# One-hots in batches of three: destination one-hots of three steps and source one-hots of three strips made at once, in a graph network kernel

## The chip, the cores and the metric

The kernel runs on one core of one Trainium2 chip. The metric is the device time of one launch in microseconds (us), read as the median of repeated runs. The engines are called PE (TensorE, matrix products; PEld is its weight load), DVE (VectorE), ACT (ScalarE), POOL (GpSimd) and SP (SyncE, which only issues transfers).

## The reference, cut to what matters

```python
def _gin_conv(x, src, dst, edge_attr, w1, b1, bn_w, bn_b, w2, b2, ew, eb):
    edge_emb = edge_attr @ ew.T + eb
    n = x.shape[0]                                                    # 3125 nodes, 128 features
    agg_x = jax.ops.segment_sum(x[src], dst, num_segments=n) + x      # 103125 edges, sorted by dst
    agg_e = jax.ops.segment_sum(edge_emb, dst, num_segments=n) + eb
    h = jnp.concatenate([agg_x, agg_e], axis=1)
    h = h @ w1.T + b1
    mean = jnp.mean(h, axis=0)
    var = jnp.mean((h - mean) ** 2, axis=0)
    h = (h - mean) * jax.lax.rsqrt(var + BN_EPS) * bn_w + bn_b
    h = jax.nn.relu(h)
    return h @ w2.T + b2

h = jnp.maximum(_layernorm(x, axis=-1), 0.0)
for l in range(5):
    h = _gin_conv(h, src, dst, edge_attr, W1[l], B1[l], BNW[l], BNB[l], W2[l], B2[l], EW[l], EB[l])
    if l < 4:
        h = jax.nn.relu(h)
return x + h
```

## The kernel before, in words

The kernel first builds the whole adjacency matrix on the chip: `adj` holds, for 25 tiles of 128 source nodes, the number of edges into each destination column. After that every layer's gather and segment sum is a dense product with `adj`. The change lies wholly in the building block; the five layers that follow (from 236 us of the span on) are untouched.

The 3150 columns of `adj` are built in 175 **strips** of 18 columns, each strip in six groups of three columns. For a strip, DVE writes one-hot rows of the source node of up to 128 edges per group: `lo_oh` (source modulo 128, 6 x 128 elements) and `a_oh` (source tile and column in the group, 6 x 76 elements), both bf16, in `one_hots` (helper line L488). PE multiplies them group by group (`counts`, L852), adds the self loops with a product of the identity (L860), and ACT copies the finished strip from PSUM into `adj` (L1002). `PAIR` strips share one call of `one_hots`, and the results lie in `SLOTS` = 2 buffers: batch n may be written only when the last strip of batch n-2 is counted (`s_cnt`).

Beside the strips run 74 **steps** that sum the edge attributes by destination. In a step DVE writes a destination one-hot of 11 rows of edges x 40 columns in fp32 (`dst_one_hots`, L669), and PE multiplies it into the sums (`attr_step`, L883). Steps 0 to 5 come before strip 0; then strip u is followed by step u+6 (`LEAD` = 6), up to strip 67. A step's one-hot lies in one of `DST_SLOTS` = 2 buffers.

A group can have more edges than 128. For each of seven chunks (25 strips) the two fullest groups get an extra **overflow** batch of 2 tiles, at the strips `OV_AT`. An overflow batch takes one of the same two one-hot slots as a whole batch. POOL adds its counts to `adj` (`add_overflow`, L625).

The order of the rest is written out by hand by strip number: keys of the edges (`keys`, L693 to L698, at strips 3, 18, 20, ... 30), picking the overfull groups at strip 32, the layer norm of x on ACT (squares at strips 20 to 32, L1052; then a square root, L1056; then at strip 34 three DVE operations from L798 on), POOL's part of the normalised x (L614), and a check of the input (`CHECK_AT` = 74, POOL line L655). From strip 68 on PE also carries the first layer's aggregation: 150 pairs of products (L494) spread over 106 strips (`agg0_steps`), one or two pairs after each strip's counts.

Every wait is on a semaphore, and each engine executes its own list in order. All buffers are carved from memory that the layers use later; POOL's indirect transfers have a descriptor memory of its own, 16384 bytes of every partition by default.

Of the kernel before, what the change touches and what calls it, by code (L numbers as in the profile page):

```python
# [4 lines left out]
P = 128  # L5
N_NODES, D = 3125, 128
N_EDGES, EDGE_F = 103125, 16
HID = 2 * D
# [8 lines left out]
SG = 6  # L17
# [5 lines left out]
CW = COLS // CHUNKS  # L23
# [5 lines left out]
AP = AW + 1  # L29
SLOTS = 2  # L30
DST_SLOTS = 2
CNT_BANKS = 3

# [62 lines left out]
PICK_AT, OV_KEYS_AT, CHECK_AT = 32, 45, 74  # L96
PAIR = 2
OV_AT = (56, 60, 74, 98, 124, 148, 170)
SPARE_ROWS, LO_AT = 6, 2250
# [99 lines left out]
def gin_program(nc, x, first, dst_lin, pair_lin, order, dst_win, src, dst, attr, consts, wpack, mpack, out, rest_dram, starts, picks):  # L199
    assert COLS % CHUNKS == 0 and CW % SC == 0 and CHUNKS % 2 == 1 and UNITS % 2 == 1  # L200
    assert SG * AW <= 512 and PAD_TILES % BATCH == 0 and TILES * P >= N_EDGES and STEPS * RUN <= TILES
    with ExitStack() as whole:
# [105 lines left out]
        with ExitStack() as ctx:  # L308
# [12 lines left out]
            ones = sb(ctx, "ones", [P, 1], F32)  # L321
            mt0 = sb(ctx, "edge_weights_f0", [SK, HID], F32)
            top = sb(ctx, "largest_excess", [CHUNKS, 8], F32)
# [3 lines left out]
            pick_j, pick_col, pick_i = picked[:, 0, :], picked[:, 1, :], picked[:, 2, :]  # L327

            h1_words = h1[:, 0, :].bitcast(BF16)

# [11 lines left out]
            carve = carver()  # L342
            lo_oh = [carve(PAIR * SG * P), h1[:, 1, LO_AT:LO_AT + PAIR * SG * P // 2].bitcast(BF16)]
            a_oh = [carve(PAIR * SG * AP) for _ in range(SLOTS)]
            key_lo = carve(KEYS * 2).rearrange("p (g t) -> p g t", t=2)
            uw0, row0 = lo_oh[0][:, 0:2 * HID].bitcast(F32), lo_oh[0][:, 2 * HID:2 * HID + 8 * D].bitcast(F32).rearrange("p (n f) -> p n f", n=4)
            ab0, ub0 = a_oh[0][:, 0:8].bitcast(F32), a_oh[0][:, 8:12].bitcast(F32)

            sums = agg0[0:REC, 0:CW]  # L350
            at = CW
            dst_oh = agg0[:, at:at + DST_SLOTS * RUN * DW].rearrange("p (b x) -> p b x", b=DST_SLOTS)
            at += DST_SLOTS * RUN * DW
# [3 lines left out]
            assert at + DW <= 4 * CW and LO_AT >= 5 * CW  # L357
            at = LO_AT + PAIR * SG * P // 2
            ov_st = agg0[:, at:at + OV * AW // 2].bitcast(BF16)
# [149 lines left out]
            with nc.Block() as block:  # L509
# [150 lines left out]
                def _(dve):  # L660
                    V = nc.vector
                    steps = Steps(dve, s_chain)

                    def dst_one_hots(i):

                        if i >= DST_SLOTS:
                            dve.wait_ge(s_step, i - DST_SLOTS + 1)
                        k, t = i // 3, (i % 3) * RUN
                        V.tensor_tensor(dst_oh[:, i % DST_SLOTS, :].rearrange("p (q w) -> p q w", q=RUN),  # L669
                                        iota_d.unsqueeze(1).to_broadcast([P, RUN, DW]),  # L670
                                        rel_d[:, k, t:t + RUN].unsqueeze(2).to_broadcast([P, RUN, DW]),
                                        ALU.is_equal).then_inc(s_doh, 1)
# [84 lines left out]
                    dst_one_hots(0)  # L757
                    dst_one_hots(1)
                    block_starts(0)
                    block_starts(1)  # L760
                    for i in range(2, LEAD):
                        dst_one_hots(i)
                        rows_before(i)
# [4 lines left out]
                    row_indices(2, BLOCKS)  # L768
                    for u in range(STRIPS):
                        for c in range(CHUNKS):  # L770
# [53 lines left out]
                def _(pe):  # L824
# [39 lines left out]
                    def attr_step(i):  # L864

                        pe.wait_ge(s_doh, i + 1)
                        k = i // 3
# [3 lines left out]
                        for q in range(RUN):  # L871
                            t = (i % 3) * RUN + q
                            c0 = window_of(i, q)
                            for c in range(CHUNKS):
                                a, b = max(c0, c * CW), min(c0 + DW, (c + 1) * CW)
                                if a >= b:
                                    continue
                                opens = c not in begun
                                if opens:
                                    begun.add(c)  # L880
                                    if c >= 2:
                                        pe.wait_ge(s_sums, c - 1)
                                last = nc.tensor.matmul(att_ps[c % 2][0:REC, a - c * CW:b - c * CW],  # L883
                                                        attr_i[:, k, t * REC:(t + 1) * REC],
                                                        dst_oh[:, i % DST_SLOTS, q * DW + a - c0:q * DW + b - c0],
                                                        start=opens, stop=True, skip_group_check=True)
# [70 lines left out]
                def _(act):  # L957
# [32 lines left out]
                    for u in range(STRIPS):  # L990
# [35 lines left out]
                        if u == CHECK_AT:  # L1026
                            act.wait_ge(s_doh, STEPS)
                            act.wait_ge(s_step, STEPS)
# [746 lines left out]
```

## Time and profile before

| what | value |
|---|---|
| median of 3 runs | 633.62 us (633.28 to 634.35) |
| profiled execution, first to last instruction (span) | 632.5 us |
| mean granted TensorE clock, share of full | 0.993 |
| PE busy | 594.6 us (94%) |
| DVE busy | 330.2 us (52%) |
| ACT busy | 252.7 us (40%) |
| POOL busy | 64.8 us (10%) |

The trace gives the profiled execution's own time as its span of 632.5 us; the median of the runs is 1.1 us longer, which is what lies around the first and the last instruction together with the scatter of the runs. Shares over the whole span mix two stages: the building of `adj` (0 to 236 us), in which DVE, PE and ACT all work, and the layers, in which PE is busy nearly without a break. So the rows further down are taken by stage.

### The profile page before, as it was taken

What the parts mean: (1) busy time and instruction counts of PE and PEld (TensorE: products, weight loads), DVE (VectorE), ACT (ScalarE), POOL (GpSimd) and SP (SyncE); (2) the same over time, 40 slices, a digit from 0 to 9 for tenths busy, and PEclk for the clock granted to TensorE, in tenths of its full rate; (3) what the DMA queues carried; (4) which work ended last, traced back from release to release, by engine and by line L of the source; (5) the groups of instructions that cost most, each with busy time, mean ns of one, the idle gap of its engine ahead of it and who ended that gap; (6) DMA issues with size and microseconds to landing.
All of it is one profiled execution on the core that took longest, in us unless ns stands there. A gap on an engine that the chain in (4) does not pass through costs nothing.

```text
span 632.5 us, 13074 instructions
## 1 busy us (share of the span) xinstructions
PE 594.6 (94%) x5565; PEld 368.8 (58%) x5565; DVE 330.2 (52%) x688; ACT 252.7 (40%) x552; POOL 64.8 (10%) x68
## 2 busy tenths in 40 slices
PE   6789798989999989999999999999999999999996
PEld 5677687755566644744447644448544458444456
DVE  6999989979999946612214521116411118201124
ACT  0378967757666615502114311116111117011223
POOL 5650115411100000000000000000000000000004
PEclk9899999999999999999999999999999999999999
DMA  4990000000000000100000100000100000100024
GB/s 149 326 298 7 3 4 29 7 5 5 5 5 1 6 4 3 34 1 1 1 1 2 34 1 1 1 1 2 35 1 1 1 1 1 34 2 1 1 60 145
DMA packets 13321, 19.23 MB, mean 30 GB/s; under 512 B 2263, under 2 KB 7397, under 8 KB 13251
## 3 DMA queue, kind: packets, MB, share of 16 engines
q1 hardware_dynamic: 12099, 16.00, 8.3%
q0 software_dynamic: 1152, 2.20, 1.4%
q8 instruction: 56, 0.92, 0.6%
q14 instruction: 14, 0.11, 0.1%
HBM read 16.26 MB, written 1.60 MB: 28 GB/s over the span
## 4 chain that ended last, share of the span: by engine, by line
PE 57%; DMA 1%; DVE 1%; POOL 1%; ACT 1%; issue 0%; POOLq 0%; SPq 0%; DVEq 0%
PE bank L1399 41%; PE bank L1460 7%; PE bank L1435 6%; PE bank L1430 2%; DMA h_pieces<-x 1%; POOL h_pieces L1591 1%; DVE bn_stats L1615 1%; ACT h L1533 1%; PE bank L257 0%; DVE bn_small L1621 0%; PE bank L283 0%; ACT bn_small L1529 0%; POOLq L1354 0%; SPq L1373 0%; DVE bn_small L1626 0%
## 5 line engine op out<-in xcount | busy, mean ns | idle before, releaser
L1399 PE MATMUL bank<-adj,h_pieces 128*128 128x504 bf16 (+1 forms) x1372 | 263.5, 351 | 0.0
L1399 PEld LDWEIGHTS bank<-adj,h_pieces 128*128 128x128 f16 x1372 | 123.0, 97 | 141.4 <-issue 10.2
L1615 DVE BATCH_NORM_STATS2 bn_stats<-bank 128x6 f32<-128x504 f32 (+1 forms) x70 | 42.7, 627 | 221.1 <-PE bank L1435 220.6
L1002 ACT ACTIVATE adj<-bank 128x450 bf16<-128x450 f32 x175 | 95.0, 549 | 56.8 <-PE bank L860 53.6
L1514 ACT ACTIVATE h<-bank 128x504 f32<-128x504 f32 (+1 forms) x28 | 15.2, 544 | 226.5 <-PE bank L1399 226.5
L488 DVE TENSOR_TENSOR h<-iota_lo,h 128x1536 bf16<-128x1536 bf16 (+2 forms) x95 | 86.8, 914 | 10.0 <-PE bank L860 7.7
L494 PE MATMUL bank<-adj,h_pieces 128*128 128x450 bf16 x343 | 82.6, 352 | 1.1 <-POOL adj L625 1.1
L883 PE MATMUL bank<-h,adj 128*17 128x40 f32 (+11 forms) x1752 | 75.8, 202 | 7.7 <-DVE h L669 5.5
L852 PE MATMUL bank<-h 128*128 128x75 bf16 x1064 | 68.1, 199 | 15.7 <-DVE h L488 14.4
L852 PEld LDWEIGHTS bank<-h 128*128 128x128 bf16 x1064 | 55.0, 98 | 44.5 <-DVE h L488 22.9
L883 PEld LDWEIGHTS bank<-h,adj 128*17 128x17 f32 x1752 | 65.7, 101 | 12.7 <-DVE h L669 10.3
L1435 PE MATMUL bank<-h,weights 128*128 128x504 f32 (+1 forms) x140 | 60.5, 543 | 0.0
L1460 PE MATMUL bank<-weights,h 128*128 128x128 f32 (+1 forms) x500 | 57.7, 276 | 2.8 <-ACT h L1533 2.8
L1460 PEld LDWEIGHTS bank<-weights,h 128*128 128x128 f32 (+1 forms) x500 | 55.9, 189 | 4.1 <-issue 2.8
L488 DVE TENSOR_TENSOR h<-iota_a,key_a 128x912 bf16<-128x912 bf16 (+2 forms) x95 | 57.6, 606 | 0.0
L669 DVE TENSOR_TENSOR h<-h,adj 128x440 f32<-128x440 f32 x74 | 49.4, 680 | 3.7 <-PE bank L883 2.7
L1591 POOL TENSOR_TENSOR h_pieces<-h_pieces,weights 128x512 f32<-128x512 f32 (+1 forms) x7 | 6.7, 992 | 384.5 <-DMA h_pieces<-x 384.5
L1519 ACT ACTIVATE h<-bank,weights 128x504 f32<-128x504 f32 x45 | 30.7, 682 | 36.9 <-DVE bn_stats L1615 36.3
L1435 PEld LDWEIGHTS bank<-h,weights 128*128 128x128 f32 x140 | 25.8, 190 | 18.2 <-issue 14.4
L494 PEld LDWEIGHTS bank<-adj,h_pieces 128*128 128x128 f16 x343 | 25.9, 96 | 14.7 <-POOL adj L625 1.5
L860 PE MATMUL bank<-ident 128*128 128x18 bf16 x197 | 31.1, 175 | 0.0
L1533 ACT ACTIVATE h<-h,bn_small 128x512 f32<-128x512 f32 (+1 forms) x35 | 26.1, 799 | 4.6 <-DVE bn_small L1629 4.1
(163 smaller groups left out, 383.2 us busy)
## 6 DMA issues: line engine op xcount, KB each, us to landing
adj<-attr SPq DMA_DIRECT2D x1, 2524.5 KB
adj<-attr SPq DMA_DIRECT2D x1, 1963.5 KB, 14.7
weights<-wpack SPq DMA_DIRECT2D x5, 323.0 KB, 2.9
out<-h SPq DMA_DIRECT2D x6, 256.0 KB
adj<-attr SPq DMA_DIRECT2D x1, 1402.5 KB, 5.9
adj<-attr SPq DMA_DIRECT2D x2, 561.0 KB, 5.2
h<-mpack SPq DMA_DIRECT2D x5, 179.0 KB, 2.3
adj<-order SPq DMA_DIRECT2D x2, 202.0 KB, 2.5
```

Of the source, the lines that this page charges most:

```text
L488: return nc.vector.tensor_tensor(out.rearrange("p (j c t) -> p j c t", j=j, t=2), pairs.unsqueeze(1).to_broadcast([P, j, n // 2, 2]), key. ...
L494: last = nc.tensor.matmul(bank[:, 0:CW], hp[:, k, s, :], adj[:, k, ds(c * CW, CW)], start=(k == 0 and s == 0), stop=stop and s == pieces_o ...
L669: V.tensor_tensor(dst_oh[:, i % DST_SLOTS, :].rearrange("p (q w) -> p q w", q=RUN), iota_d.unsqueeze(1).to_broadcast([P, RUN, DW]), rel_d[ ...
L852: last = nc.tensor.matmul(cnt_ps[n % CNT_BANKS][:, g * AW:(g + 1) * AW], lo[:, g * P:(g + 1) * P], a[:, g * AP:g * AP + AW], start=(g == 0 ...
L860: last = nc.tensor.matmul(to[:, :, k, :], ident, ident_pad[:, at:at + SC], start=False, stop=True, skip_group_check=True)
L883: last = nc.tensor.matmul(att_ps[c % 2][0:REC, a - c * CW:b - c * CW], attr_i[:, k, t * REC:(t + 1) * REC], dst_oh[:, i % DST_SLOTS, q * D ...
L1002: nc.scalar.activation(out_view(u), bank_view(n % CNT_BANKS), ACT.Copy).then_inc(s_ev, 1)
L1399: last = nc.tensor.matmul(agg_ps[b][:, 0:w], hp[:, k, s, :], adj[:, k, c * LW:c * LW + w], start=(k == 0 and s == 0), stop=stop and s == p ...
L1435: nc.tensor.matmul(w1_bank(c, h), wp[:, W1A + h * P:W1A + (h + 1) * P], sums_of(c), start=False, stop=True).then_inc(w1_done, 1)
L1460: last = nc.tensor.matmul(w2_ps[u % FIRST_UNITS][0:r, j * P:(j + 1) * P], h1[:, h, a:a + r], wp[:, W2T + h * P:W2T + (h + 1) * P], start=( ...
L1533: nc.scalar.activation(v, v, ACT.Relu, bias=shift[:, h, 0:1], scale=scale[:, h:h + 1]).then_inc(relu_done, 1)
L1615: V.bn_stats(stats[:, h, ds(c * 6, 6)], w1_bank(c, h)).then_inc(st_done, 1)
```

## The change

`PAIR` becomes 3, so one call of `one_hots` serves three strips; `dst_one_hots` takes three steps at once (33 rows of 40 columns, one row of `rel_d`). There are still two slots of each kind. The places `OV_AT` of the overflow batches move to multiples of three.
```diff
+DST_BATCH = 3
-PAIR = 2
-OV_AT = (56, 60, 74, 98, 124, 148, 170)
+PAIR = 3
+OV_AT = (57, 60, 75, 99, 126, 150, 171)
...
+            dst_spare = sb(ctx, "dst_onehots", [P, ROW_TILES * DW], F32)
+            lo_spare = sb(ctx, "lo_onehots", [P, PAIR * SG * P], BF16)
+            a_spare = sb(ctx, "a_onehots", [P, PAIR * SG * AP], BF16)
...
-            lo_oh = [carve(PAIR * SG * P), h1[:, 1, LO_AT:LO_AT + PAIR * SG * P // 2].bitcast(BF16)]
-            a_oh = [carve(PAIR * SG * AP) for _ in range(SLOTS)]
+            lo_oh = [carve(PAIR * SG * P), lo_spare[:, :]]
+            a_oh = [h1[:, 1, LO_AT:LO_AT + PAIR * SG * AP // 2].bitcast(BF16), a_spare[:, :]]
...
-                    def dst_one_hots(i):
-
-                        if i >= DST_SLOTS:
-                            dve.wait_ge(s_step, i - DST_SLOTS + 1)
-                        k, t = i // 3, (i % 3) * RUN
-                        V.tensor_tensor(dst_oh[:, i % DST_SLOTS, :].rearrange("p (q w) -> p q w", q=RUN),
-                                        iota_d.unsqueeze(1).to_broadcast([P, RUN, DW]),
-                                        rel_d[:, k, t:t + RUN].unsqueeze(2).to_broadcast([P, RUN, DW]),
+                    def dst_one_hots(k):
+
+                        if k >= DST_SLOTS:
+                            dve.wait_ge(s_step, DST_BATCH * (k - DST_SLOTS + 1))
+                        n = RUN * min(DST_BATCH, STEPS - DST_BATCH * k)
+                        V.tensor_tensor(dst_oh[k % DST_SLOTS][:, 0:n * DW].rearrange("p (q w) -> p q w", q=n),
+                                        iota_d.unsqueeze(1).to_broadcast([P, n, DW]),
+                                        rel_d[:, k, 0:n].unsqueeze(2).to_broadcast([P, n, DW]),
                                         ALU.is_equal).then_inc(s_doh, 1)
...
-                        if u + LEAD < STEPS:
-                            dst_one_hots(u + LEAD)
+                        if (u + LEAD + 1) % DST_BATCH == 0 and LEAD + 1 < u + LEAD + 1 < STEPS:
+                            dst_one_hots((u + LEAD + 1) // DST_BATCH)
...
-                        pe.wait_ge(s_doh, i + 1)
+                        pe.wait_ge(s_doh, i // DST_BATCH + 1)
...
-    nc = bacc.Bacc("TRN2", target_bir_lowering=False, num_devices=1)
+    nc = bacc.Bacc("TRN2", target_bir_lowering=False, num_devices=1, dynamic_dma_scratch_size=4096)
```

The order of DVE ahead of strip 0, before (L669 is a destination one-hot, L675 and L686 count rows for the edge gathers, L693 to L698 are the first keys, L488 is the first pair of source one-hots):

```order
L669 TENSOR_TENSOR h<-h,adj 128x440 [waits iotas_made,dve_chain]
L669 TENSOR_TENSOR h<-h,adj 128x440
L686 TENSOR_SCALAR adj,count_in_row<-adj,thr 60x256 [waits row0_loaded]
...
L675 TENSOR_SCALAR adj,count_firsts<-adj,thr 126x402 x3
L680 CAST row_index<-count_firsts 126x7 [waits dve_chain]
L488 TENSOR_TENSOR h<-iota_lo,h 128x1536 [waits keys_out]
L488 TENSOR_TENSOR h<-iota_a,key_a 128x912
```

and after the change, where the same lines are L673, L679, L690 and L492:

```order
L673 TENSOR_TENSOR h<-h,adj 128x1320 [waits iotas_made,dve_chain]
L690 TENSOR_SCALAR adj,count_in_row<-adj,thr 60x256 [waits row0_loaded]
...
L679 TENSOR_SCALAR adj,count_firsts<-adj,thr 126x402 x3
L684 CAST row_index<-count_firsts 126x7 [waits dve_chain]
L673 TENSOR_TENSOR h<-h,adj 128x1320 [waits attr_step_summed]
L492 TENSOR_TENSOR h<-iota_lo,h 128x2304 [waits keys_out]
L492 TENSOR_TENSOR h<-iota_a,key_a 128x1368
```

The third batch of destination one-hots now stands between the row indices and the first source one-hots, which are half as long again.

DVE around the fourth overflow batch (128x256 and 128x152), before: strips 96 and 97, the overflow, strips 98 and 99, a small flag, strips 100 and 101.

```order
248 L488 TENSOR_TENSOR h<-iota_lo,h 128x1536 [waits tiles_counted,keys_out]
249 L488 TENSOR_TENSOR h<-iota_a,key_a 128x912
250 L488 TENSOR_TENSOR h<-iota_lo,h 128x256 [waits tiles_counted,keys_out]
251 L488 TENSOR_TENSOR h<-iota_a,key_a 128x152
252 L488 TENSOR_TENSOR h<-iota_lo,h 128x1536 [waits tiles_counted,keys_out]
253 L488 TENSOR_TENSOR h<-iota_a,key_a 128x912
254 L811 TENSOR_SCALAR flag<-bank 1x1 [waits bad_summed]
255 L488 TENSOR_TENSOR h<-iota_lo,h 128x1536 [waits tiles_counted,keys_out]
```

After: strips 96 to 98, the flag, the overflow, strips 99 to 101, strips 102 to 104.

```order
184 L492 TENSOR_TENSOR lo_onehots<-iota_lo,h 128x2304 [waits tiles_counted,keys_out]
185 L492 TENSOR_TENSOR a_onehots<-iota_a,key_a 128x1368
186 L815 TENSOR_SCALAR flag<-bank 1x1 [waits bad_summed]
187 L492 TENSOR_TENSOR h<-iota_lo,h 128x256 [waits tiles_counted,keys_out]
188 L492 TENSOR_TENSOR h<-iota_a,key_a 128x152
189 L492 TENSOR_TENSOR lo_onehots<-iota_lo,h 128x2304 [waits tiles_counted,keys_out]
190 L492 TENSOR_TENSOR a_onehots<-iota_a,key_a 128x1368
191 L492 TENSOR_TENSOR h<-iota_lo,h 128x2304 [waits tiles_counted,keys_out]
```

The overflow batch still takes a slot between two whole batches; the batch behind it is written into the slot of the batch ahead of it, and is half as long again.

POOL around the third overflow: before, the two additions to `adj` (L625) stand ahead of the two operations of the input check (L655).

```order
L625 TENSOR_TENSOR adj<-adj,h 128x25x3
L655 TENSOR_TENSOR adj<-adj 128x403 [waits attr_step_summed,order_loaded]
L655 TENSOR_TENSOR adj<-adj 128x403
L621 TENSOR_LOAD picked_columns
L621 ISA x2
```

After the change (L659 is the check, L629 the addition), the check stands ahead of them, since the third overflow has moved from strip 74 to strip 75.

```order
L659 TENSOR_TENSOR adj<-adj 128x403 [waits attr_step_summed,order_loaded]
L659 TENSOR_TENSOR adj<-adj 128x403
L625 TENSOR_LOAD picked_columns
...
L629 ISA [waits counts_evacuated]
L629 TENSOR_TENSOR adj<-adj,h 128x25x3
```

The check no longer waits for the counts of an overflow batch, only for the last step and its own data.

## Rows read from the trace of the kernel before

**Rows 1.** The page's head.
```profile
span 632.5 us, 13074 instructions
```
**Rows 2.** The chain that ended last: start us, us, what; its start behind the building.
```profile
237.04 0.58 PE bank L1430 x2
```
**Rows 3.** Busy time by stretch: us, then busy us and count of each engine.
```profile
60.00:80.00 20.00, 16.38 (x341) 13.70 (x338) 19.58 (x55) 18.20 (x64) 3.58 (x2) 0.95 0.02 3
170.00:180.00 10.00, 10.00 (x137) 6.64 (x136) 9.55 (x15) 7.32 (x14) 0.00 (x0) 1.00 0.01 2
```
**Rows 4.** DVE's groups by shape, 0 to 245 us: busy us, mean ns, idle before.
```profile
L488 DVE TENSOR_TENSOR h<-iota_lo,h 128x1536 bf16<-128x1536 bf16 x87 | 84.1, 967 | 8.3 <-PE bank L860 6.1
L488 DVE TENSOR_TENSOR h<-iota_a,key_a 128x912 bf16<-128x912 bf16 x87 | 55.6, 639 | 0.0
L669 DVE TENSOR_TENSOR h<-h,adj 128x440 f32<-128x440 f32 x74 | 49.4, 680 | 3.7 <-PE bank L883 2.7 <-remote 0.6
```
**Rows 5.** DVE in order of time from 60.8 us: start us, us.
```profile
60.84 0.95 DVE L488 TENSOR_TENSOR h<-iota_lo,h 128x1536 bf16<-128x1536 bf16 x1
61.71 0.63 DVE L488 TENSOR_TENSOR h<-iota_a,key_a 128x912 bf16<-128x912 bf16 x1
62.25 0.61 DVE L669 TENSOR_TENSOR h<-h,adj 128x440 f32<-128x440 f32 x1
62.78 0.22 DVE L693 TENSOR_SCALAR adj<-adj 126x128 int32<-126x128 int32 x1
```
**Rows 6.** PE in order of time: a strip's counts, and what follows its step.
```profile
121.36 0.39 PE L852 MATMUL bank<-h 128*128 128x75 bf16 x6
...
122.58 0.39 PE L503 MATMUL bank<-h,diag_a 102*102 102x450 bf16 x1
```
**Rows 7.** ACT and DVE around the layer norm's square root, in order of time.
```profile
55.72 0.55 ACT L1002 ACTIVATE adj<-bank 128x450 bf16<-128x450 f32 x1 [0.84 <-PE bank L860]
76.58 0.34 ACT L1056 ACTIVATE adj<-adj,const_rows 128x25 f32<-128x25 f32 x1
78.19 0.30 DVE L798 RECIPROCAL adj<-adj 128x25 f32<-128x25 f32 x1
```
**Rows 8.** Waits of PE, 20 to 130 us, then 130 to 240: us, times, longest.
```profile
PE bank L852 <- DVE h L488: 5.9, 10, 1.1
...
PE bank L852 <- DVE h L488: 5.5, 6, 1.2
```
**Rows 9.** DVE and PE at the fifth overflow, in order of time.
```profile
180.82 0.96 DVE L488 TENSOR_TENSOR h<-iota_lo,h 128x1536 bf16<-128x1536 bf16 x1 [0.83 <-PE bank L860]
181.32 0.23 PE L852 MATMUL bank<-h 128*128 128x75 bf16 x2
182.38 0.38 PE L852 MATMUL bank<-h 128*128 128x75 bf16 x6 [0.82 <-DVE h L488]
```
**Rows 10.** PE's last aggregation products of the building.
```profile
224.92 5.50 PE L494 MATMUL bank<-adj,h_pieces 128*128 128x450 bf16 x28 [1.12 <-POOL adj L625]
```
**Rows 11.** POOL's input check and the wait of PE behind it.
```profile
142.15 2.77 POOL L655 TENSOR_TENSOR adj<-adj 128x403 int32<-128x403 int32 x2
145.46 0.38 PE L852 MATMUL bank<-h 128*128 128x75 bf16 x6 [1.18 <-DVE h L488]
```
**Rows 12.** POOL and DVE where POOL's tensor operations meet DVE's.
```profile
95.57 5.80 POOL L614 TENSOR_TENSOR h_pieces<-adj,h_pieces 128x512 f16<-128x512 f32 x1 [3.90 <-ACT h_pieces L980]
109.04 2.14 DVE L669 TENSOR_TENSOR h<-h,adj 128x440 f32<-128x440 f32 x2
```
**Rows 13.** PE after its longest wait, and the stretch behind (PEclk is third from the end).
```profile
76.38 0.96 PE L883 MATMUL bank<-h,adj 128*17 128x40 f32 x22 [1.96 <-DVE h L669]
78.00:82.00 4.00, 3.87 (x68) 3.59 (x65) 3.35 (x8) 1.10 (x2) 1.93 (x2) 0.57 0.02 4
```
**Rows 14.** POOL's row gathers: busy, mean ns; then median us from issue to landing.
```profile
L593 POOL DMA_INDIRECT adj<-dst_lin,row_index x9 | 11.8, 1310 | 8.5 <-DVE row_index L680 6.3 <-issue 2.1
adj<-dst_lin,row_index POOLq DMA_INDIRECT x9, 7.5
```

More of the change, by code:

```diff
@@ L321, in gin_program @@
             ones = sb(ctx, "ones", [P, 1], F32)
-            mt0 = sb(ctx, "edge_weights_f0", [SK, HID], F32)
             top = sb(ctx, "largest_excess", [CHUNKS, 8], F32)
@@ L342, in gin_program @@
             carve = carver()
-            lo_oh = [carve(PAIR * SG * P), h1[:, 1, LO_AT:LO_AT + PAIR * SG * P // 2].bitcast(BF16)]
-            a_oh = [carve(PAIR * SG * AP) for _ in range(SLOTS)]
+            lo_oh = [carve(PAIR * SG * P), lo_spare[:, :]]
+            a_oh = [h1[:, 1, LO_AT:LO_AT + PAIR * SG * AP // 2].bitcast(BF16), a_spare[:, :]]
             key_lo = carve(KEYS * 2).rearrange("p (g t) -> p g t", t=2)
             uw0, row0 = lo_oh[0][:, 0:2 * HID].bitcast(F32), lo_oh[0][:, 2 * HID:2 * HID + 8 * D].bitcast(F32).rearrange("p (n f) -> p n f", n=4)
-            ab0, ub0 = a_oh[0][:, 0:8].bitcast(F32), a_oh[0][:, 8:12].bitcast(F32)
+            mt0 = lo_oh[0][0:SK, 2 * HID + 8 * D:4 * HID + 8 * D].bitcast(F32)
+            ab0, ub0 = (lo_oh[0][:, 4 * HID + 8 * D + a:4 * HID + 8 * D + b].bitcast(F32) for a, b in ((0, 8), (8, 12)))
             sums = agg0[0:REC, 0:CW]
             at = CW
-            dst_oh = agg0[:, at:at + DST_SLOTS * RUN * DW].rearrange("p (b x) -> p b x", b=DST_SLOTS)
-            at += DST_SLOTS * RUN * DW
+            dst_oh = (agg0[:, at:at + ROW_TILES * DW], dst_spare[:, :])
+            at += ROW_TILES * DW
             piece = agg0[0:SK, at:at + CW // 2].bitcast(BF16)
@@ L356, in gin_program @@
             iota_d = agg0[:, at:at + DW]
-            assert at + DW <= 4 * CW and LO_AT >= 5 * CW
-            at = LO_AT + PAIR * SG * P // 2
+            assert at + DW <= 5 * CW and LO_AT >= 5 * CW and ROW_TILES == DST_BATCH * RUN
+            at = LO_AT + PAIR * SG * AP // 2
             ov_st = agg0[:, at:at + OV * AW // 2].bitcast(BF16)
@@ L757, in _ @@
                     dst_one_hots(0)
-                    dst_one_hots(1)
                     block_starts(0)
                     block_starts(1)
-                    for i in range(2, LEAD):
-                        dst_one_hots(i)
-                        rows_before(i)
+                    dst_one_hots(1)
+                    for b in range(2, LEAD):
+                        rows_before(b)
                     keys(0)
@@ L768, in _ @@
                     row_indices(2, BLOCKS)
+                    dst_one_hots(2)
                     for u in range(STRIPS):
@@ L884, in attr_step @@
                                                         attr_i[:, k, t * REC:(t + 1) * REC],
-                                                        dst_oh[:, i % DST_SLOTS, q * DW + a - c0:q * DW + b - c0],
+                                                        dst_oh[k % DST_SLOTS][:, t * DW + a - c0:t * DW + b - c0],
                                                         start=opens, stop=True, skip_group_check=True)
@@ L1026, in _ @@
                         if u == CHECK_AT:
-                            act.wait_ge(s_doh, STEPS)
+                            act.wait_ge(s_doh, -(-STEPS // DST_BATCH))
                             act.wait_ge(s_step, STEPS)
```

## The prediction

> **What bounds the kernel now.** I read the chain that ended last first. Followed back, it does not reach the building of `adj`: behind 237 us it is PE's products, layer after layer [rows 2]. So the change moves the end only by the time at which the building ends; whatever it saves there comes off the 632.5 us one for one [rows 1]. The busy times by stretch then show two halves of the building. Up to strip 67 (about 130 us) DVE is full: 19.58 of 20 us between 60 and 80, with ACT at 18.20 and PE at 16.38 [rows 3]. From strip 68 on PE carries the aggregation as well and is full, 10.00 of 10 between 170 and 180 [rows 3]; DVE's 9.55 there is followed by no wait of PE. There PE loses time only at the overflow batches and once at POOL's check. Across the whole building PE waits for source one-hots 5.9 us before 130 us and 5.5 after [rows 8].
>
> **What is saved.** Between consecutive starts a `lo` of 1536 elements takes 0.87 us, an `a` of 912 takes 0.54, a destination one-hot of 440 takes 0.53 [rows 5]. `lo` less `a` is 0.33 us for 624 elements, 0.52 ns each, so about 0.066 us of each is fixed; I use the same for the fp32 one, which leaves it 1.05 ns per element. The new sizes then cost 1.27 (2304), 0.78 (1368) and 1.45 us (1320): a source pair of three strips 2.05 us instead of 1.41 for two, three steps 1.45 instead of 1.58. The shapes count 87 full source pairs and 74 destination one-hots [rows 4]; with the last short pair, 88 pairs become 59 and 74 become 25. That removes 58 + 49 = 107 instructions, 7.1 us of DVE. Of these, 49 + 22 = 71, or 4.7 us, lie ahead of strip 69, where DVE is full; the other 2.4 lie where PE is full and are hidden by it, so they are worth nothing.
>
> **How much of the 4.7 us arrives.** Three things eat at it. First, the start: the third destination batch now stands ahead of the first source pair, and that pair is longer, so strip 0 becomes ready about 1.4 us later (1.45 + 0.64, less 0.65 from four destination one-hots before it, 2.1 us, becoming one batch). That is repaid, since these one-hots are needed anyway.
>
> Second, ACT. From the evacuation at 55.72 us on ACT never idles until the square root, which ends at 76.92; DVE asks for it at 78.19 [rows 7]. So DVE has 1.27 us of room at this gate. By the savings alone (36 strips of 0.066 x (2/3 + 1/3) = 0.066 us each) it would come 2.4 us earlier, and strips 33 to 35 stand behind the same place. ACT itself can start at most 0.84 us earlier (its last idle time), so the gate passes between 1.3 and 2.1 us; I take 1.8.
>
> Third, strips 36 to 67. A strip without chunk work takes PE 1.22 us [rows 6]; DVE takes 0.68 + 0.48 = 1.16 a strip now instead of 1.23, plus what POOL's tensor operations cost it: two destination one-hots that take 1.06 us took 2.14 beside one of them [rows 12], about 1 us for each of six. So PE becomes the bound for most of this stretch, and the 2.1 us of savings (32 x 0.066) count only where PE waits today. Deeper buffers (six steps ready instead of two) remove about half of PE's 5.9 us that fall here, say 1.5; but the overflow batches at 57 and 60 cost 0.64 each more (next part). That leaves +0.2. Together 2.0 us gained at strip 68. Bounds: nothing, if the gate and the two overflows take all of it, and 4.7.
>
> **What is lost.** An overflow batch takes a slot of its own between two whole batches. The batch behind it goes into the slot of the batch ahead, so DVE can't begin it before that one's last strip is counted. In the row DVE starts at 180.82 after waiting 0.83 us, PE counts the overflow at 181.32 and then waits 0.82 until 182.38 [rows 9]: 1.41 of work plus 0.15 lies between the start and PE's restart. With 2.05 instead of 1.41 every such wait grows by 0.64, since what PE has to do meanwhile (one or two aggregation pairs and the overflow's products) stays. Behind strip 68 there are five: 3.2 us. At the last one the strip ahead (170 instead of 169) carries one pair instead of two by the spreading formula: a pair takes 0.39 us (5.50 us for 28 products) [rows 10], so that wait grows by 0.4 more. Sum 3.6; where the new places shift other work, 3.2 to 4.1.
>
> One wait goes. POOL's check ran 2.77 us beside DVE and PE then waited 1.18 us at 145.46 [rows 11]. The check now stands ahead of the third overflow's additions and waits only for the last step, so it starts about 10 us earlier, near strip 68; DVE then has nearly 1 us of room per batch while PE runs the seventh chunk's stack products. I count it as gone: -1.2 (bounds 0 and -1.2). Net loss behind strip 68: 2.4 to 2.8 us; I take 2.8, since the wait at the third overflow was cut by work that has moved off it.
>
> What else moves costs nothing: the new buffer places keep both slots, the waits on batches stand where the waits on steps stood, and the end of the building (last strip, POOL's addition, 25 tiles of aggregation) is the same chain.
>
> **The sum.** 632.5 - 2.0 + 2.8 = 633.3 us of span; the runs' median of 633.62 is 1.1 above the span, so I forecast **634.4 us**. That is 0.1% slower, within the 0.2% (about 1.27 us) that a measurement of this kernel can tell from no change. On its own this case spans 632.4 to 634.9.
>
> **A rule against the change.** The trace shows that DVE and POOL hold each other up: POOL's operation begun at 95.57 took 5.80 us, and the check's took 2.77 for two [rows 11, 12]. The Trainium skill, "SBUF — State Buffer", section "Who interferes with whom", says why: an instruction of VectorE with two SBUF inputs and a GpSimd instruction that reads SBUF exclude each other, and the second one waits until the first has finished. By that rule POOL's wait would grow from one short DVE instruction to one long one, up to 1.45 us; POOL has idle time at each of these places, so the sum by the rule and by the rows is the same unless POOL's delay reaches PE, which no row before shows. I leave it in the range.
>
> **The rivals.**
> - *Faster: the savings arrive in full.* The 4.7 us all reach strip 68, if ACT keeps up and the buffers cover the overflows at 57 and 60. For it: DVE 19.58 of 20 us [rows 3]. Against it: the gate of 1.27 us [rows 7] and PE's 1.22 us a strip. 633.6 - 4.7 + 2.8 = 631.7 us. It decides above 4.1 us of gain. Chance 0.22.
> - *Slower: nothing arrives.* The gate and the coarser hand-over (PE gets three strips at once, and DVE must wait for all three) use up the gain: 633.6 + 2.8 = 636.4 us. It decides below 1.5 us of gain. Chance 0.24.
> - *Slower: PE's clock falls.* Behind its wait of 1.96 us, with a second one close by, PE ran from 78 to 82 us at a granted 0.57, near the lower of its two levels (1.2 of 2.4 GHz) [rows 13]; behind 1.18 and 0.82 us it did not fall. The waits at overflows three, four and seven come to about 1.8 us. Four us at 0.57 lose 1.7 us of work, so one fall gives 636.1 and three 639.5. Chance 0.11.
> - *The descriptor memory.* If a quarter of it made POOL hold each gather until the one before had landed (7.5 us each, where POOL is busy for 1.31 with one [rows 14]), the seven row gathers would end some 40 us later and DVE would stand for the last keys: 20 us or more, 655. Against it: there are only 20 such transfers. Chance 0.03. The Trainium skill, "DMA: Bandwidth & Descriptors", sections "Terms" and "The descriptor swizzle", gives 16 bytes for a descriptor and 9 per engine for a transfer over 128 partitions. By these pages 20 transfers would take an estimated 180 of 256 places, and nothing would wait; no run here shows it.
>
> **How the numbers follow.** The forecast has 0.40. Faster by over 0.2%: 0.22 (first rival) + 0.02 from the forecast's edge; slower: 0.24 + 0.11 + 0.03 less what of the second rival lies inside 634.9, 0.36; same 0.40. The range from 631.6 to 638.0 holds the first two rivals and one fall of the clock; the descriptor case, several falls and part of the faster case are left out.
>
> **What would show it.** Right: source pairs of 1.27 + 0.78 us and destination one-hots of 1.45; five waits of PE at overflows behind strip 68 of 1.4 to 1.9 us instead of about 0.8 to 1.2; no wait of PE behind POOL's check, which runs near 130 us; strip 68 about 2 us earlier; DVE waiting for ACT ahead of L798's counterpart. Wrong: strip 68 over 4 us earlier or no earlier, a granted clock well under 1 behind an overflow, or POOL's transfers spread out.

## The result and the profile after

The change made the kernel slower by about half a per cent: 637.36 us median (636.83 to 637.98, 5 runs) beside 633.62 (633.28 to 634.87, 5 runs) of the kernel before on the same chip. The ratio is 1.0052, its 95% interval 1.0042 to 1.0063, so 2.7 to 4.0 us. The forecast was 634.4 us and no change that can be measured.

The head of the page [rows 1] and the windows of the kernel after (columns as in [rows 3]):

```profile
span 636.2 us, 12938 instructions
```

```profile
60.00:80.00 20.00, 17.43 (x373) 14.91 (x369) 17.04 (x43) 19.94 (x71) 3.40 (x2) 0.97 0.02 3
78.00:82.00 4.00, 4.00 (x64) 3.67 (x65) 2.89 (x5) 2.50 (x5) 1.54 (x2) 0.58 0.03 4
...
163.00:167.00 4.00, 3.34 (x48) 2.31 (x49) 3.85 (x4) 1.92 (x4) 1.29 (x2) 1.00 0.00 0
186.00:190.00 4.00, 3.53 (x48) 2.38 (x49) 4.00 (x5) 2.45 (x5) 0.61 (x1) 1.00 0.05 16
224.00:228.00 4.00, 2.94 (x37) 1.87 (x37) 2.38 (x7) 2.28 (x5) 0.03 (x1) 1.00 0.00 0
```

Between 60 and 80 us DVE fell from 19.58 busy to 17.04 of 20: it has less work there, as forecast. But it stands idle for the rest, and ACT, 18.20 before, is full at 19.94. Behind the overflows (the last three windows) the granted clock is 1.00.

The new sizes, DVE of the kernel after in order of time, beside [rows 5]:

```profile
57.39 1.35 DVE L492 TENSOR_TENSOR h<-iota_lo,h 128x2304 bf16<-128x2304 bf16 x1
58.66 0.87 DVE L492 TENSOR_TENSOR h<-iota_a,key_a 128x1368 bf16<-128x1368 bf16 x1
59.44 0.23 DVE L697 TENSOR_SCALAR adj<-adj 126x128 int32<-126x128 int32 x1
...
71.36 1.53 DVE L673 TENSOR_TENSOR dst_onehots<-h,adj 128x1320 f32<-128x1320 f32 x1
72.80 0.29 DVE L715 TENSOR_TENSOR adj<-adj 7x150 f32<-7x150 int32 x1
```

From start to start that is 1.27, 0.78 and 1.44 us: the sizes of the forecast. The instruction counts are 688 and 581 on DVE, the 107 fewer that were counted.

The fifth overflow on DVE and PE of the kernel after, in order of time, answering [rows 9]:

```profile
184.11 1.36 DVE L492 TENSOR_TENSOR lo_onehots<-iota_lo,h 128x2304 bf16<-128x2304 bf16 x1 [1.81 <-PE bank L864]
185.39 1.02 DVE L492 TENSOR_TENSOR a_onehots<-iota_a,key_a 128x1368 bf16<-128x1368 bf16 x1
...
184.62 0.23 PE L856 MATMUL bank<-h 128*128 128x75 bf16 x2
186.47 0.39 PE L856 MATMUL bank<-a_onehots,lo_onehots 128*128 128x75 bf16 x6 [1.62 <-DVE a_onehots L492]
```

DVE stands 1.81 us for a slot, then PE counts the overflow and stands 1.62 us for the pair that DVE could not begin earlier; before, it stood 0.82. The five such waits behind strip 68 are 1.84, 1.84, 1.62, 1.62 and 1.84 us, 8.76 together, where they were 0.66, 1.20, 0.82, 0.82 and 0.82, 4.32 together.

What DVE waits for, 19 to 128.6 us (us in total, times, longest), first in the kernel before, then after:

```profile
DVE h L669 <- PE bank L883: 2.7, 5, 0.9
DVE h L669 <- remote: 0.6, 1, 0.6
DVE h_pieces L803 <- ACT h_pieces L980: 0.4, 1, 0.4
DVE h L488 <- PE bank L860: 0.3, 1, 0.3
```

```profile
DVE h L673 <- PE bank L887: 3.5, 3, 1.7
DVE dst_onehots L673 <- PE bank L887: 3.1, 3, 1.4
DVE h_pieces L807 <- ACT h_pieces L984: 2.1, 1, 2.1
DVE adj L802 <- ACT adj L1060: 1.2, 1, 1.2
DVE h L492 <- PE bank L864: 0.6, 2, 0.3
```

This is where the saving (4.7 us by the forecast's count) went: DVE stands 10.5 us instead of 4.0 ahead of strip 66. Of the 6.5 more, 3.9 are waits for a slot of destination one-hots (6.6 instead of 2.7), 1.2 the gate at the square root, 1.7 the wait for ACT's last high piece, and the rest source slots less the one wait on a remote event.

That last wait, ACT, DVE and PE of the kernel after, each in order of time:

```profile
126.90 0.55 ACT L1006 ACTIVATE adj<-bank 128x450 bf16<-128x450 f32 x1 [0.89 <-PE bank L864]
127.34 0.63 ACT L511 ACTIVATE edge_sums<-bank,const_rows 102x450 bf16<-102x450 f32 x1
127.86 0.31 ACT L984 ACTIVATE h_pieces<-adj 128x128 f16<-128x128 f32 x1
...
128.20 0.28 DVE L807 TENSOR_TENSOR h_pieces<-adj,h_pieces 53x128 f16<-53x128 f32 x1 [2.12 <-ACT h_pieces L984]
128.52 1.36 DVE L492 TENSOR_TENSOR h<-iota_lo,h 128x2304 bf16<-128x2304 bf16 x1
...
130.71 0.38 PE L856 MATMUL bank<-h 128*128 128x75 bf16 x6 [1.73 <-DVE h L492]
```

L807 (L803 before) makes the low part of the last half piece. It stands on DVE ahead of the batch of strips 66 to 68 and needs ACT's last high piece, which stands on ACT behind the evacuation of strip 64. Strip 64 was the first of its pair; now it is the second of the batch of 63 to 65 that DVE has only just made. So DVE waits for PE to count two strips and for ACT behind it, does 0.3 us of work, and only then makes 2.05 us of one-hots, for which PE stands 1.73 us.

### The profile page after: what moved, and what is told of

Its sections match the earlier page's. It is cut to its first block, busy times and chain, and to the rows that moved or that the text cites. A ratio compares the mean times of both kernels' runs of the same rounds, so it can differ in the third digit from the quotient of the medians.

```text
span 636.2 us, 12938 instructions
## 1 busy us (share of the span) xinstructions
PE 596.0 (94%) x5565; PEld 372.1 (58%) x5565; DVE 320.9 (50%) x581; ACT 252.1 (40%) x552; POOL 69.7 (11%) x68
## 4 chain that ended last, share of the span: by engine, by line
PE 57%; DMA 1%; DVE 1%; POOL 1%; ACT 1%; issue 0%; POOLq 0%; SPq 0%; DVEq 0%
PE bank L1403 41%; PE bank L1464 7%; PE bank L1439 6%; PE bank L1434 2%; DMA h_pieces<-x 1%; POOL h_pieces L1595 1%; DVE bn_stats L1619 1%; ACT h L1537 1%; PE bank L258 0%; DVE bn_small L1625 0%; PE bank L284 0%; ACT bn_small L1533 0%; POOLq L1358 0%; SPq L1377 0%; DVE bn_small L1630 0%
## 5 line engine op out<-in xcount | busy, mean ns | idle before, releaser
L1403 PEld LDWEIGHTS bank<-adj,h_pieces 128*128 128x128 f16 x1372 | 123.0, 97 | 141.4 <-issue 10.2
L856 PE MATMUL bank<-h 128*128 128x75 bf16 x562 | 36.1, 200 | 14.9 <-DVE h L492 14.7
L492 DVE TENSOR_TENSOR h<-iota_lo,h 128x2304 bf16<-128x2304 bf16 (+1 forms) x33 | 43.2, 1309 | 10.2 <-PE bank L864 9.7
L856 PEld LDWEIGHTS bank<-h 128*128 128x128 bf16 x562 | 28.8, 99 | 29.9 <-DVE h L492 16.9
L887 PE MATMUL bank<-h,adj 128*17 128x40 f32 (+8 forms) x886 | 40.6, 207 | 2.4 <-DVE h L673 2.0
L492 DVE TENSOR_TENSOR lo_onehots<-iota_lo,h 128x2304 bf16<-128x2304 bf16 (+2 forms) x33 | 39.0, 1181 | 6.3 <-PE bank L864 5.5
L887 PE MATMUL bank<-dst_onehots,adj 128*17 128x40 f32 (+7 forms) x866 | 37.6, 202 | 1.4 <-issue 1.4
L856 PE MATMUL bank<-a_onehots,lo_onehots 128*128 128x75 bf16 x502 | 32.4, 199 | 6.9 <-DVE a_onehots L492 6.8
L856 PEld LDWEIGHTS bank<-a_onehots,lo_onehots 128*128 128x128 bf16 x502 | 26.6, 99 | 20.9 <-DVE a_onehots L492 8.7
L887 PEld LDWEIGHTS bank<-h,adj 128*17 128x17 f32 x886 | 35.3, 104 | 4.3 <-DVE h L673 2.1
```

Source lines behind the costliest of these rows:

```text
L492: return nc.vector.tensor_tensor(out.rearrange("p (j c t) -> p j c t", j=j, t=2), pairs.unsqueeze(1).to_broadcast([P, j, n // 2, 2]), key. ...
L856: last = nc.tensor.matmul(cnt_ps[n % CNT_BANKS][:, g * AW:(g + 1) * AW], lo[:, g * P:(g + 1) * P], a[:, g * AP:g * AP + AW], start=(g == 0 ...
L1403: last = nc.tensor.matmul(agg_ps[b][:, 0:w], hp[:, k, s, :], adj[:, k, c * LW:c * LW + w], start=(k == 0 and s == 0), stop=stop and s == p ...
```

## Where the time goes, stage by stage

Three starts cut the building into stretches that can be compared over all runs: ACT's last full high piece (at strip 60), PE's first aggregation product (strip 68), and DVE's first operation that waits for the last strip to be counted. In the profiled executions they are at 121.87, 131.84 and 223.32 us before and at 122.38, 133.27 and 227.24 after. The table gives each profiled execution of the experiments below too.

| kernel | to strip 60 | 60 to 68 | 68 to the end | ratio to before (95%) |
|---|---|---|---|---|
| before | 121.87 | 9.97 | 91.48 | 1 |
| after | 122.38 | 10.89 | 93.97 | 1.0052 (1.0042 to 1.0063) |
| after again (e9) | 122.55 | 10.89 | 93.96 | 1.0048 (1.0029 to 1.0067) |
| descriptor memory alone (e1) | 123.01 | 9.96 | 91.50 | 0.9996 (0.9983 to 1.0009) |
| destination batches alone (e2) | 122.63 | 10.12 | 91.49 | 0.9961 (0.9945 to 0.9976) |
| source batches alone (e3) | 128.74 | 12.17 | 93.99 | 1.0221 (1.0200 to 1.0242) |
| after, own overflow buffer (e4) | 120.39 | 10.90 | 84.86 | 0.9887 (0.9868 to 0.9906) |
| before, own overflow buffer (e5) | 120.69 | 10.11 | 86.07 | 0.9902 (0.9885 to 0.9919) |
| after, half piece later (e6) | 119.69 | 9.09 | 93.97 | 1.0009 (0.9996 to 1.0022) |
| destination batches, own buffer (e7) | 121.38 | 9.73 | 85.66 | 0.9875 (0.9852 to 0.9898) |
| after, earlier start (e8) | 120.16 | 10.89 | 93.98 | 1.0056 (1.0035 to 1.0078) |
| before, half piece later (e10) | 121.23 | 9.81 | 91.48 | 0.9985 (0.9964 to 1.0005) |
| e7 and half piece later (e11) | 118.77 | 8.65 | 85.66 | 0.9848 (0.9821 to 0.9876) |
| e4 and half piece later (e12) | 122.48 | 9.10 | 84.84 | 0.9871 (0.9844 to 0.9898) |

The last two stretches repeat within 0.03 us wherever the code of the stretch is the same (93.96 to 93.99; 91.48 to 91.50; 10.89 to 10.90). The first one scatters by some 2 to 3 us between executions, so it is read from the medians: 3.3 us in all, less 2.49 behind strip 68 and 0.92 between strips 60 and 68, leaves about nothing for it (-0.7 to +0.6 by the interval).

A part of that scatter goes with the granted clock, which falls to the lower of its two levels at other times in each execution. From 20 to 36 us, first in the kernel before, then after, and two steps of the kernel after around the end of such a fall (PE had just stood for the first source one-hots, 3.04 us before and 5.14 after):

```profile
20.00:36.00 16.00, 15.56 (x314) 13.19 (x311) 14.67 (x32) 8.61 (x26) 10.57 (x8) 0.89 1.05 316
20.00:36.00 16.00, 14.75 (x281) 13.01 (x282) 13.74 (x21) 6.58 (x17) 11.39 (x7) 0.79 1.05 322
...
23.85 1.65 PE L887 MATMUL bank<-h,adj 128*17 128x40 f32 x22
...
27.84 0.96 PE L887 MATMUL bank<-dst_onehots,adj 128*17 128x40 f32 x22
```

PE is nearly full there, and the 22 matmuls of a step take 1.65 us at the lower level where they take 0.96 at the higher one. With the start of the kernel before the granted clock of these 16 us was also 0.86 (e1) and 0.84 (e10), with that of the kernel after also 0.85 (e9), so no run here separates the change's part in it from chance. In e2, the four executions with a mean granted clock of 0.989 or less took 632.8 to 635.2 us and the eight with 0.991 or more 630.2 to 632.4; in e4 and e5, whose executions spread by less than 2 us, no such order shows. From strip 60 to strip 68 and from there to the end the clock is 1.00 in both kernels, so the 3.41 us lost in these two stretches are not the clock's.

## The experiments

**e1, the descriptors' memory alone.** Only the last line of the change, on the kernel before.

```diff
-    nc = bacc.Bacc("TRN2", target_bir_lowering=False, num_devices=1)
+    nc = bacc.Bacc("TRN2", target_bir_lowering=False, num_devices=1, dynamic_dma_scratch_size=4096)
```

> The kernel before with nothing changed but the descriptors' memory (4096 instead of the default). If the loss comes from the larger one-hots, this is the time of before, 633.0 to 634.3 us, with POOL's gathers starting and landing where they did. If the smaller descriptor memory carries the loss or a part of it, 635 us or more, and POOL's transfers are spread out.

Measured 633.74 us beside 634.25, ratio 0.9996: nothing. The row gathers of the kernel after (busy, mean ns; then median us from issue to landing) say the same beside [rows 14]:

```profile
L597 POOL DMA_INDIRECT adj<-dst_lin,row_index x9 | 13.6, 1516 | 7.3 <-DVE row_index L684 5.2 <-issue 2.1
adj<-dst_lin,row_index POOLq DMA_INDIRECT x9, 6.7
```

POOL issues one every 1.5 us and they land after 6.7 us, so none waits for the one before.

**e2 and e3, the halves of the change.** In e2 the source batches stay pairs at the old places, in the new buffers; in e3 the source batches and places are the new ones and the destination lines are those of before (both edits are shown against the kernel after).

```diff
-PAIR = 3
-OV_AT = (57, 60, 75, 99, 126, 150, 171)
+PAIR, HELD = 2, 3
+OV_AT = (56, 60, 74, 98, 124, 148, 170)
```

```diff
-                        if (u + LEAD + 1) % DST_BATCH == 0 and LEAD + 1 < u + LEAD + 1 < STEPS:
-                            dst_one_hots((u + LEAD + 1) // DST_BATCH)
+                        if u + LEAD < STEPS:
+                            dst_one_hots(u + LEAD)
```

> Destination one-hots in batches of three steps, source one-hots in batches of two strips at the old overflow places. Theory (the loss sits in the source batches): overflow waits of PE stay at 0.7 to 1.2 us, no long DVE wait for ACT's last high piece ahead of strip 66, 632.1 to 634.1 us. Rival (the long destination instruction, held up by POOL, and the late strip 0 lose the first half): strip 66 starts 1 to 2 us later than before and the time is 634.8 to 636 us.

> Source one-hots in batches of three strips, destination one-hots one step at a time as before. Theory: both losses are here, some 1.6 us by strip 66 (DVE waits about 2 us for ACT's last high piece with the batch of 66 to 68 behind it) and 2.3 us or more at the five overflows, so 636.0 to 638 us. Rival (the destination batches lose the first half): only the overflows' share, 634.8 to 636.0 us, and strip 66 starts within 0.5 us of before.

e2 measured 631.62 us, ratio 0.9961: the destination batches alone make the kernel faster by 2.5 us, somewhat more than expected. (Its profiled execution took 635.22, 3.6 above the median, so its first stretch in the table says little; the other two are no shorter than before, so the gain lies ahead of strip 60.) e3 measured 647.42, ratio 1.0221, 9 us beyond either expectation. So the halves don't add up, and neither theory had seen why. What DVE waits for in e3, 20 to 137 us:

```profile
DVE h L672 <- PE bank L886: 9.4, 14, 1.1
DVE h L491 <- PE bank L863: 2.2, 2, 1.6
DVE h_pieces L806 <- ACT h_pieces L983: 1.2, 1, 1.2
```

By the order on DVE, with two slots for single steps a source batch stands on DVE behind a step whose slot comes free only when PE has used the first strip of the batch ahead. Two strips of PE's 1.22 us are then left to cover 2.05 us of one-hots and the steps between; with destination batches all three are. DVE waits 14 times and 9.4 us for steps, where the kernel before has 5 and 2.7; that this is where e3 loses is read from the order and these waits, and no run tried it alone. The source batches need the destination batches; the destination batches don't need them. Added to the destination batches, the source batches cost 0.91% (1.0052 less 0.9961), 5.8 us: by the table 2.48 behind strip 68 and 0.77 between strips 60 and 68, which leaves about 2.5 ahead of strip 60, as much as the destination batches had gained there.

**e4, e5 and e7, overflows in a buffer of their own.** The overflow's one-hots (256 and 152 elements) get a third, small slot, and a regular batch waits for the regular batch two ahead; the order on each engine stays. On the kernel after (e4, the edit below), on the kernel before with the small descriptor memory and two new small tensors (e5), on e2 (e7).

```diff
+            lo_oh.append(carve(OV * P))
+            a_oh.append(carve(OV * AP))
...
-                        if n >= SLOTS:
-                            dve.wait_ge(s_cnt, last_counted(n - SLOTS) + 1)
-                        equal(lo_oh[n % SLOTS][:, 0:tiles * P], iota_lo, key_lo[:, g:g + tiles], P, tiles)
+                        if same_slot(n) is not None:
+                            dve.wait_ge(s_cnt, last_counted(same_slot(n)) + 1)
+                        equal(lo_oh[slot_of(n)][:, 0:tiles * P], iota_lo, key_lo[:, g:g + tiles], P, tiles)
...
```

> The changed kernel, but overflow one-hots go to a small buffer of their own, so that a regular batch waits only for the regular batch two ahead. Theory (an overflow that takes a whole slot makes PE wait for a whole batch): the five waits behind strip 68, 8.8 us in the changed kernel, shrink to under 0.4 us each, and the one at strip 57 (1.12 us) shrinks too: 7 to 9.5 us less, 628 to 630.5 us. Rival (the wait comes from DVE being late in any case, or comes back at the evacuation or at POOL's additions): the waits only move, 633 to 637 us.

> The kernel before (pairs of strips, single destination steps) with overflow one-hots in a small buffer of their own, which also takes the smaller descriptor memory for its room. Theory: the wait behind an overflow was there already, only shorter; the five waits behind strip 68 (0.66 + 1.20 + 0.82 + 0.82 + 0.82 = 4.3 us) go, so 4 to 5.5 us less than before, a ratio of 0.991 to 0.994. Rival (in the kernel before DVE is late there in any case): under 2 us less, 0.997 or more.

> Destination one-hots in batches of three steps, source one-hots in pairs, and the small buffer of their own for overflows. Theory (once overflows take no slot, three strips to a batch and two are the same): within 0.2% of the same buffer with batches of three strips (0.9887), so 0.987 to 0.991. Rival A (three strips save DVE time in the first half that arrives): 0.992 or more. Rival B (three strips cost there, by the coarser hand-over): under 0.9865.

e4 measured 626.77 us, ratio 0.9887, below its range. All waits of PE in e4 from 130 to 218 us:

```profile
PE bank L511 <- POOL adj L642: 1.1, 1, 1.1
PE bank L520 <- ACT h L524: 0.4, 2, 0.2
PE bank L869 <- ACT h L1014: 0.3, 1, 0.3
```

No wait for a one-hot is left, and the stretch behind strip 68 is 9.1 us shorter (93.97 to 84.86) for 8.76 us of waits; so the wait behind an overflow is the slot, and not that DVE is late. e5 measured 627.79, ratio 0.9902, below its range too: the same edit gives the kernel before 5.4 us behind strip 68 (waits for one-hots fall from 5.5 to 1.1), so the flaw was there, and the change raised its price. e7 measured 626.36, ratio 0.9875. Beside e4's 0.9887 the intervals overlap: once overflows take no slot, the medians cannot tell pairs and batches of three apart. By the table batches of three are 0.8 us shorter behind strip 68 and 1.2 us longer between strips 60 and 68.

**e6, e10, e11 and e12, the half piece one strip later.** L807 goes behind the source batch that it held up: on the kernel after (e6), before (e10), e7 (e11) and e4 (e12).

```diff
-                        if u == NORM_AT + 4 * UNITS + 1:
+                        if u == NORM_AT + 4 * UNITS + 2:
```

> The changed kernel with the last low half piece (which waits for ACT's last high piece) one strip later on DVE, behind the source batch of strips 66 to 68 instead of ahead of it. Theory: PE's wait of 1.73 us at strip 66 falls below 0.7 and the time by 1.0 to 1.7 us, a ratio to before of 1.0025 to 1.0035. Rival (the aggregation of strip 68 waits for that piece anyway, so the wait moves there): within 0.4 us of the changed kernel, 1.0045 or more.

> The kernel before with the last low half piece one strip later on DVE, behind the pair of strips 66 and 67. Theory (the round trip DVE, PE, ACT, DVE at that piece was there before and cost PE its wait of 1.10 us; the change made it longer, as the strip that it waits for is now the second of its batch): 0.5 to 1.2 us less than before, 0.998 to 0.9992. Rival (it cost nothing before, all of its price is the change's): 0.9995 or more.

> Destination one-hots in batches of three, source one-hots in pairs, overflows in a small buffer of their own, and the last low half piece one strip later. Theory (the parts add up, 0.9875 without the last one, whose wait is 1.10 us there): 0.9848 to 0.987. Rival (the piece is waited for at strip 68 instead): 0.9875 or more.

> The changed kernel with overflows in a small buffer of their own and the last low half piece one strip later. Theory (0.9887 without the last one; its move took 1.8 us or more off the changed kernel): 0.984 to 0.9865, as fast as pairs with both or faster, since three strips then cost nothing. Rival (without the overflow waits PE reaches strip 68 in need of that piece): 0.988 or more.

e6 measured 634.76 us, ratio 1.0009, better than the theory's range and no longer to be told from before. DVE and then PE of e6, in order of time:

```profile
123.32 1.48 DVE L492 TENSOR_TENSOR h<-iota_lo,h 128x2304 bf16<-128x2304 bf16 x1
124.72 0.86 DVE L492 TENSOR_TENSOR h<-iota_a,key_a 128x1368 bf16<-128x1368 bf16 x1
125.61 0.28 DVE L807 TENSOR_TENSOR h_pieces<-adj,h_pieces 53x128 f16<-53x128 f32 x1
```

```profile
125.33 0.96 PE L887 MATMUL bank<-dst_onehots,adj 128*17 128x40 f32 x22
126.22 0.39 PE L856 MATMUL bank<-h 128*128 128x75 bf16 x6
```

Strip 66 starts without a wait, and the stretch from 60 to 68 goes from 10.89 to 9.09 us: 1.80 us is the price of that place. The other 0.9 us of e6's gain lies in the first stretch, where executions scatter. e12 shows the same 1.80 (10.90 to 9.10), though its ratio of 0.9871 misses the expected 0.984 to 0.9865 and is not clear of e4's: its first stretch took 2.1 us more than e4's. e10's ratio, 0.9985, lies in the range of the theory, but its interval holds 1, and the stretch decides for the rival: 9.97 to 9.81, only 0.16 us. In the kernel before, PE's wait of 1.10 us at strip 66 falls to 0.56 in e10 and the stretch hardly gets shorter, so most of that wait was DVE being late in any case. So the price of L807's place is nearly all the change's. In e11 it is 1.08 us (9.73 to 8.65); e11 measured 624.82, ratio 0.9848, the fastest of all and 1.5% faster than the kernel before.

**e8, an earlier start.** The third destination batch goes behind the first source batch.

```diff
                     row_indices(2, BLOCKS)
-                    dst_one_hots(2)
...
                             one_hots(batch_at(u), SG * u, strips * SG)
+                        if u == 0:
+                            dst_one_hots(2)
```

> The changed kernel with the third destination batch behind the first source batch instead of ahead of it, so strip 0 starts about 1.5 us earlier. Theory (the late start is repaid by strip 51, since the one-hots are needed anyway): strip 66 within 0.5 us of the changed kernel, a ratio to before of 1.004 to 1.0065. Rival (the late start costs to the end, as ACT is full from there on and its gate and its last piece come later by it): 1.2 to 2 us less, 1.002 to 1.0035.

Strip 0 starts at 19.63 instead of 21.25 us, and the time is 637.63, ratio 1.0056, inside the theory's range: nothing is won, the late start is repaid. (Strip 66 came 2.2 us earlier in its profiled execution, at 128.49 us, but that one was 1.6 us under its median, and the one of the kernel after 0.6 above its own.)

**e9, the changed kernel again,** as the reference on the chip of the last three:

> The changed kernel once more, on the same chip as the next three, as their reference. All theories: 1.004 to 1.0065 times the kernel before. Where the executions differ, PE's waits for nothing that the profile shows (between 36 and 60 us) account for it.

637.93 us, ratio 1.0048, which agrees with the first measurement. The second half of the expectation does not hold: PE stands 3.2 us between 36 and 60 us for nothing that the profile shows, 1.7 in the first profile of this kernel, and the first stretch is only 0.17 us longer.

## Why the forecast missed

637.36 us lies inside the stated range of 631.6 to 638.0, close to its upper end, but not by the sum that the forecast rests on. By its own sign it was wrong: strip 68 was to come about 2 us earlier, and "no earlier" was to count against it; in the profiled executions it came 1.43 us later.

**Sizes and counts** held: 1.27, 0.78, 1.44 us, 107 instructions. The fixed 0.066 us of each is what the Trainium skill, "Perfetto Trace Analysis", section "Optimizing Scalar/DVE Operations", puts at about 60 ns for DVE on SBUF; the trace agrees (the new sizes give 0.064 us for the bf16 one-hots and 0.075 for the fp32 ones, for which the forecast had taken the same value).

**The start** is 1.95 us late instead of 1.4, and repaid, as forecast (e8).

**"Together 2.0 us gained at strip 68" is the term that failed.** Measured: 0.92 us lost between strips 60 and 68, and about nothing gained ahead of them. Three of its parts were wrong.
- *"Deeper buffers ... remove about half of PE's 5.9 us."* Behind strip 0 PE still waits 5.9 us for source one-hots up to 130 us (11.0 by the two groups below, less 5.14 at strip 0), and another 1.73 at strip 66, which falls just behind 130 us here and just ahead of it (1.10) in the kernel before. So nothing of it was removed. The buffers hold more but come free only in whole batches, and DVE, whose waits the sum left out, stands 3.9 us more for them. Of the parts of this loss only the source batches' share is shown by runs (e2 against after); that waits for destination slots make up the most of it is read from DVE's waits, and a third slot was not tried. DVE's waits alone do not give the time: in e2, which is faster than before, they come to 8.2 us in the same stretch.
- *The gate* was there as forecast: DVE stands 1.17 us for the square root. But it did not pass 1.8 us earlier: at 76.2 to 79.1 us in the six runs with both batches (after, e4, e6, e8, e9, e12; mean 77.7), at 77.6 to 79.4 in the four with neither (before, e1, e5, e10; mean 78.4). That is 0.6 us, within the scatter; ACT, which it waits for, is full there. Why the gate moved so little is argued from that; no run took work off ACT.
- *"What else moves costs nothing"* overlooked L807. The change did not touch its line, but moved the batch boundaries around it: 1.80 us in the new place (e6), against 0.16 in the old (e10).

Waits of PE for one-hots in the kernel after, 20 to 130 us and then 130 to 240, beside [rows 8]:

```profile
PE bank L856 <- DVE h L492: 7.7, 5, 5.1
PE bank L856 <- DVE a_onehots L492: 3.3, 4, 1.7
...
PE bank L856 <- DVE h L492: 7.0, 4, 1.8
PE bank L856 <- DVE a_onehots L492: 3.5, 2, 1.8
```

**The loss behind strip 68** held in kind, and its size by some luck: 2.49 us for 2.8. Its parts were off in opposite directions: the waits at overflows grew by 4.44 instead of 3.6 (1.18 at the third and 1.02 at the last, 0.64 to 0.80 between), above the bound of 4.1; and PE is busy 0.58 us less in the stretch (84.76 for 85.34), which the forecast did not have. The wait of 1.18 us behind POOL's check is gone as forecast, though the check was not its only cause: with the check in its old place the overflows' own buffer leaves PE no wait for a one-hot above 0.64 us behind strip 68 in e5 and above 0.38 in e7. The check of the kernel after:

```profile
133.26 2.78 POOL L659 TENSOR_TENSOR adj<-adj 128x403 int32<-128x403 int32 x2 [6.98 <-PE bank L887]
```

**The rivals.** "Nothing arrives" came nearest: 636.4 us, and the 0.92 us between strips 60 and 68, which no rival had, on top. The clock did not fall behind an overflow, even after waits of 1.84 us: 1.00 in the windows above, while the low 0.58 at 78 to 82 us was there before [rows 13]; the falls ahead of that, from 20 us on, were in no rival. The descriptor memory costs nothing (e1). The estimate from the Trainium skill, "DMA: Bandwidth & Descriptors", sections "Terms" and "The descriptor swizzle", that 20 transfers fit in the smaller memory, agrees with that; it counts 9 descriptors per engine, where the section has 9 read and 9 write ones, so it holds for either side by itself.

**The rule on VectorE and GpSimd** (the Trainium skill, "SBUF — State Buffer", section "Who interferes with whom") showed, and cost nothing that PE waits for. POOL's first low pieces in the kernel after, beside [rows 12]:

```profile
91.52 1.12 POOL L618 TENSOR_TENSOR h_pieces<-adj,h_pieces 128x512 f16<-128x512 f32 x1 [11.67 <-ACT h_pieces L984]
96.87 8.55 POOL L618 TENSOR_TENSOR h_pieces<-adj,h_pieces 128x512 f16<-128x512 f32 x1 [4.23 <-ACT h_pieces L984]
```

The one at 96.87 took 8.55 us beside DVE's longer instructions, where its counterpart took 5.80 and the one at 91.52 took 1.12. So it grew by 2.75 us and not by the 1.45 at most that the forecast worked out for one longer instruction: DVE began seven instructions while it ran.

## What to carry to other kernels

Before making batches larger, list every small instruction that stands between batches and waits for another engine, and every small batch that takes a whole slot: their price grew with the batch here (the waits behind overflows from 4.32 to 8.76 us, the half piece from 0.16 to 1.80), and it ate what the fewer instructions saved. Count the waits of the engine that is relieved, too: what it saves is worth only what it does not spend standing for slots that come free a batch at a time. A small slot of its own for the odd batch was worth more (0.9 to 1.7%) than either half of the change.

## What the runs showed that was not expected

PE stands still in the middle of a group of matmuls, released by nothing that the profile shows, between 36 and 60 us and for a time that differs from execution to execution: 0.8 us in all in the kernel before, 1.7 after, 0.2 in e5, 4.1 in e7. In e7, PE in order of time:

```profile
55.82 0.61 PE L900 MATMUL bank<-dst_onehots,adj 128*17 128x40 f32 x9
58.19 1.02 PE L900 MATMUL bank<-dst_onehots,adj 128*17 128x40 f32 x13 [1.75 <-issue]
```

A step's 22 matmuls break off after the ninth and go on 1.75 us later. Some of the places recur: of the matmuls in the order in which PE runs them, the 600th is held up by 0.15 to 1.48 us in nine of the fourteen profiled executions, and the 849th by 0.24 to 1.41 in five. So these gaps belong to places in PE's list of instructions; what causes them was not tried. They do not sort the first stretch (118.8 to 123.0 us without e3) by themselves: e1, with 0.7 us of them, has the longest, and e7, with 4.1, took 121.38. From strip 60 on the same code repeats within 0.03 us, so a stretch's length told apart what medians of executions that spread by up to 5.5 us could not.
